# An attention and feed-forward block on eight cores: the second unit's maxima move between the first unit's scores, the end chain is planned with the rest, keys of two groups go in whole-length transfers, two rotation sums go to GpSimd

## The edit

The first list of maxima is cut to one unit, so that the second unit's are planned among the first unit's scores. The last unit's norm, transpose, projection, layer norms and turn are planned with everything else; the bias product of its projection is issued as an entry of its own behind "aturn", and no ring entry is issued between "proj" and "ln1" of that half. The weights of the plan are others. Keys of groups 2 and 3 are copied in transfers of 2048 columns instead of 1024. The sums of the rotated keys of chunks 2 and 3 are done by GpSimd, whose fills of the key tiles move and wait for `XN`. The scaling of w3 is planned on GpSimd as soon as the weights are split. The up projection waits for the high part of its input alone. The last layer norm and the store are done by halves of 128 rows: subtraction of the mean before the root, then a fused multiply and add.

```diff
 ORDER = [(0, 0), (1, 0), (0, 1), (1, 1), (2, 1), (3, 1), (2, 0), (3, 0)]
-KEYS_LOAD = [CH] + (G - 1) * [T // OWN]
-FIRST_UNITS = 2
+KEYS_LOAD = [CH, T // OWN, T, T]
+FIRST_UNITS = 1
...
-W = (0.167, 0.0, 7.063, 4.433, 0.167, 4.388, 0.678, 0.184, 1, 4.868, 0.154)
+W = (0.185, 0, 7.83, 8.635, 0.161, 5.907, 0, 0.156, 2, 0.959, 0.193)
...
+        if halves == HALVES and ("w3", 0) not in pool and t["pool"] + 1.26 <= until:
+            t["pool"] += 1.26
+            pool.append(("w3", 0))
...
-        if kind == "norm" and x == norm_before(1):
-            turns.append((end + hop, ("aturn", 1)))
+        if kind == "norm" and x in (norm_before(1), norm_before(0)):
+            turns.append((end + hop, ("aturn", ORDER[x][1])))
...
-            neg_row[e[1]] = 6.0 * e[1]
+            neg_row[e[1]] = 0.0
...
-        if turns:
+        held = ("proj", 0) in dve and ("ln1", 0) not in dve
+        if turns and not held:
             found.append((max(turns[0][0], free[ring % MRING]), "turn"))
...
         if not found:
             t["dve"] = max(t["dve"], later[0][0])
+            count = int((t["dve"] - t["pe"]) / 0.215)
+            if count > 0:
+                pe.append(("fill", count, st))
+                t["pe"] += 0.215 * count
             continue
...
-            t["dve"] = max(t["dve"], t["pe"] + hop) + (0.42 if kind == "max" else 0.4)
+            t["dve"] = max(t["dve"], t["pe"] + hop) + (
+                0.42 if kind == "max" else 0.4 if e[0] != "proj" else 1.1 if e[1] else 0.75)
...
+            if e == ("aturn", 0):
+                pe.append(("bias", 0))
+                t["pe"] += 0.42
...
-                if u < len(ORDER) - 1:
-                    turns.append((o_free, ("norm", u)))
+                turns.append((o_free, ("norm", u)))
-    ending = [("norm", len(ORDER) - 1), ("aturn", 0), ("proj", 0), ("ln1", 0), ("ln2", 0), ("turn", 0)]
-    pool += [("rstd", rstds), ("rstd", rstds + 1)] + [("half", n) for n in range(halves, HALVES)] + [("rstd", rstds + 2)]
-    return pe + [e for e in ending if e[0] not in VECTOR_ONLY], dve + ending, act, pool
+    assert halves == HALVES and ("w3", 0) in pool
+    return pe, dve, act, pool
...
             spread_keys(2, 0)
-            spread_keys(2, 1)
             load([(h2[:, :, :], h2_in.rearrange("(k p) n -> p k n", p=P), h2_loaded)])
             spread_keys(3, 0)
-            spread_keys(3, 1)
...
-            sp.wait_ge(out_ready, 1)
-            sp.dma_start(out_dram.rearrange("(j p) f -> p j f", p=P), yn[:, :, :]).then_inc(stored, 16)
-            sp.wait_ge(stored, 16)
+            for j in range(OWN):
+                sp.wait_ge(out_ready, j + 1)
+                sp.dma_start(out_dram[j * P:(j + 1) * P, :], yn[:, j, :]).then_inc(stored, 16)
+            sp.wait_ge(stored, 16 * OWN)
...
                 elif kind == "proj":
-                    pe.wait_ge(tail_loaded, 48)
-                    pe.wait_ge(ones_set, 1)
-                    nc.tensor.matmul(tile[:, 0:C], ones[:, :], bo[:, :], start=True, stop=False)
+                    if u:
+                        bias(u)
                     pe.wait_ge(ring_used, RING_INDEX["aturn", u] + 1)
                     last = nc.tensor.matmul(tile[:, 0:C], aT[:, u, :], wo[:, :], start=False, stop=True)
                 else:
                     pe.wait_ge(x2n_ready, 2 - e[1])
                     last = nc.tensor.transpose(tile[:, 0:P], yn[:, e[1], :], ident)
                 last.then_inc(ring_ready, 1)
+
+            def bias(j):
+
+                n = RING_INDEX["proj", j]
+                pe.wait_ge(ring_used, n - MRING + 1)
+                pe.wait_ge(tail_loaded, 48)
+                pe.wait_ge(ones_set, 1)
+                nc.tensor.matmul(ring_tile(n)[:, 0:C], ones[:, :], bo[:, :], start=True, stop=False)
...
-            firsts(8)
+            firsts(1)
...
+                if s >= len(SLOTS) + SRING:
+                    pe.wait_ge(exp_done, len(SLOTS))
+                elif s >= SRING:
...
-            rests = {("norm", len(ORDER) - 1): 2, ("aturn", 0): 2, ("proj", 0): 2, ("turn", 0): 14}
             for e in PE_ORDER[len(FIRST):]:
-                if e in rests:
-                    pe.wait_ge(exp_done, len(SLOTS))
-                    warm_up(rests[e], SBANK)
...
+                elif e[0] == "bias":
+                    bias(e[1])
...
-            pe.wait_ge(ring_used, RING_TILES)
+            pe.wait_ge(x2_high, OWN)
...
             for m in range(FT):
                 for a in range(2):
                     for n, (w, x) in enumerate(PAIRS):
+                        if x and m == 0 and a == 0:
+                            pe.wait_ge(ring_used, RING_TILES)
                         last = nc.tensor.matmul(PS[:, m, a * ROWS:(a + 1) * ROWS],
                                                 w12_parts[w][:, a, m * P:(m + 1) * P], XT2[x][:, :],
                                                 start=(n == 0), stop=(n == len(PAIRS) - 1))
...
             pe.wait_ge(w3_scaled, 1)
-            for k in range(FT):
-                pe.wait_ge(g2_done, k + 1)
-                for j in range(OWN):
+            for j in range(OWN):
+                for k in range(FT):
+                    if j == 0:
+                        pe.wait_ge(g2_done, k + 1)
                     last = nc.tensor.matmul(PS[:, 4 + j, 0:C], hC[:, k, j * P:(j + 1) * P], w3[:, k, :],
                                             start=(k == 0), stop=(k == FT - 1))
-            last.then_inc(y2_ready, 1)
+                last.then_inc(y2_ready, 1)
...
+            def k_sum(k):
+                cols = cols_of(k)
+                pool.wait_ge(k_turned, k + 1)
+                pool.wait_ge(r_turned, k + 1)
+                nc.gpsimd.tensor_tensor(K1[:, cols], K1[:, cols], K2[:, cols], ALU.add).then_inc(k_summed, 1)
+
...
+            key_ones(1)
             x_rstd(0)
             nc.gpsimd.memset(mpart[:, :, :, :, :], LOWEST).then_inc(mpart_set, 1)
-            x_rstd(1)
-            key_ones(1)
-            x_rstd(2)
+            pool.wait_ge(xn_vector, 1)
             pool.wait_ge(kp_ones, 1)
             key_ones(2)
+            x_rstd(1)
+            pool.wait_ge(xn_vector, 2)
+            pool.wait_ge(kp_ones, 2)
+            key_ones(3)
+            x_rstd(2)
             k_low_part(0)
             k_low_part(1)
             x_rstd(3)
             pool.wait_ge(pack_loaded, 16)
             nc.gpsimd.tensor_copy(V[:, 0, :, D:VW], const("real").unsqueeze(1).broadcast_to([P, H, 1])
                                   ).then_inc(v_ones, 1)
-            pool.wait_ge(kp_ones, 2)
-            key_ones(3)
+            k_sum(2)
             k_low_part(2)
+            k_sum(3)
             k_low_part(3)
...
             def y_root(n):
-                width = OWN if n == 2 * OWN else 1
                 pool.wait_ge(y_var, n + 1)
-                nc.gpsimd.tensor_tensor(rstd[:, 0:width], var[:, 0:width], nhalf[:, 0:width],
-                                        ALU.pow).then_inc(y_rstd, 1)
+                nc.gpsimd.tensor_tensor(rstd[:, n:n + 1], var[:, n:n + 1], nhalf[:, 0:1], ALU.pow).then_inc(y_rstd, 1)
...
-                elif n < 2 * OWN:
+                elif kind == "rstd":
...
-                    y_root(n)
+            for j in range(OWN):
+                y_root(2 * OWN + j)
...
-            def norm_stats(sources, tiles, n):
-
-                for src, j in zip(sources, tiles):
-                    last = nc.vector.bn_stats(stats[:, j, :], src)
-                last.then_inc(y_stats, 1)
+            def norm_stats(src, j, n):
+
+                nc.vector.bn_stats(stats[:, j, :], src).then_inc(y_stats, 1)
                 dve.wait_ge(y_stats, n)
-                for j in tiles:
-                    last = nc.vector.bn_aggr(mv[:, j, :], stats[:, j, :])
-                last.then_inc(y_aggr, 1)
+                nc.vector.bn_aggr(mv[:, j, :], stats[:, j, :]).then_inc(y_aggr, 1)
                 dve.wait_ge(y_aggr, n)
-                nc.vector.tensor_scalar(var[:, 0:len(tiles)], mv[:, tiles[0]:tiles[-1] + 1, 1], EPS, None,
-                                        ALU.add).then_inc(y_var, 1)
...
-                        n = LN_INDEX[e]
+                        n = LN_COUNT["proj", j]
                         dve.wait_ge(y_rstd, n)
                         dve.wait_ge(own_loaded, 16)
-                        nc.vector.scalar_tensor_tensor(out=Xown[:, j, :], in0=projected(j), scalar=rstd[:, 0:1],
-                                                       in1=Xown[:, j, :], op0=ALU.mult, op1=ALU.add).then_inc(sum_ready, 1)
-                        nc.vector.tensor_tensor(shift[:, j:j + 1], mv[:, j, 0:1], rstd[:, 0:1],
+                        nc.vector.scalar_tensor_tensor(out=Xown[:, j, :], in0=projected(j), scalar=rstd[:, n - 1:n],
+                                                       in1=Xown[:, j, :], op0=ALU.mult, op1=ALU.add
+                                                       ).then_inc(sum_ready if j else ring_used, 1)
```

(75 more changed lines are left out.)

## What the kernel has to compute

```python
x = x + ln(attn(ln(x)))        # q, k rotated; softmax(q k^T / sqrt(8) + causal) v; @ Wo.T + bo
x = x + ln(ffn(ln(x)))

def ffn(x):
    h = silu(x @ w1.T * s1) * (x @ w2.T * s2)
    h = gelu(h @ h1.T * s_h1)   # exact gelu
    h = gelu(h @ h2.T * s_h2)
    return h @ w3.T * s3
```

## Baseline

| quantity | value |
| --- | --- |
| time, median of 3 runs | 152.02 us (151.91 to 157.34) |
| the profiled execution's own time | 151.35 us |
| its span, slowest core | 149.5 us (cores 147.1 to 149.5) |
| TensorE products busy | 131.3 us (88%) |
| VectorE busy | 94.0 us (63%) |
| ScalarE busy | 69.2 us (46%) |
| GpSimd busy | 64.2 us (43%) |
| chain of waits, by engine | PE 39%, DVE 23%, issue 21%, ACT 7%, POOL 4%, DMA 3% |

### Its profile

One profiled execution on the slowest core, in us unless ns is written; L12 is line 12 of the kernel. 1 busy time (PEld: TensorE's weight loads), 2 busy tenths in 40 slices (PEclk: granted clock), 3 DMA queues, 4 the chain that ended last, 5 costly groups with the idle time before them and its releaser, 6 DMA issues.

```text
span 149.5 us, 3677 instructions; the slowest of 8 cores (147.1 to 149.5 us)
## 1 busy us (share of the span) xinstructions
PE 131.3 (88%) x1406; PEld 89.2 (60%) x1406; DVE 94.0 (63%) x255; ACT 69.2 (46%) x122; POOL 64.2 (43%) x115
## 2 busy tenths in 40 slices
PE   6998999997669999899999989999998993999950
PEld 2443774584257564566666756667875352999950
DVE  0358996895820399998798898787636345532123
ACT  2343589365034240196197097077754400576220
POOL 8045768222008389996996904001546014000010
PEclk9999999997555999999999999999997899599997
DMA  4999973482553793200000000000000000000001
GB/s 67 152 239 221 243 206 65 106 220 50 104 104 58 225 246 106 67 0 4 0 0 4 7 0 0 4 4 0 4 4 0 0 0 0 4 0 0 0 0 35
DMA packets 5761, 9.54 MB, mean 64 GB/s; under 512 B 945, under 2 KB 2482, under 8 KB 5746
## 3 DMA queue, kind: packets, MB, share of 16 engines
q1 hardware_dynamic: 5746, 9.32, 27.3%
HBM read 6.83 MB, written 0.13 MB: 47 GB/s over the span
## 4 chain that ended last, share of the span: by engine, by line
PE 39%; DVE 23%; issue 21%; ACT 7%; POOL 4%; DMA 3%; POOLq 1%; DVEq 0%; ACTq 0%
PE PS L642 8%; PE PS L618 7%; DVE added L1113 7%; PE PS L575 7%; DVE mpart L1116 6%; ACT PR L847 6%; PE PS L557 4%; PE PS L581 4%; DMA X<-in_x 3%; PE PS L509 3%; DVE XN L1005 1%; PE PS L538 1%; POOL rstd L893 1%; DVE stats L988 1%; DVE Q L1020 1%
## 5 line engine op out<-in xcount | busy, mean ns | idle before, releaser
L847 ACT ACTIVATE PR<-PS 128x1024 f32<-128x1024 f32 (+3 forms) x48 | 36.2, 811 | 28.6 <-PE PS L618 28.2
L1116 DVE TENSOR_REDUCE mpart<-PS 128x1 f32<-128x512 f32 x48 | 30.1, 682 | 9.3 <-PE PS L575 9.3
L575 PE MATMUL PS<-KP,QB 64*128 64x512 f32 x80 | 31.7, 499 | 1.2 <-DVE mpart L1113 0.6
L957 POOL TENSOR_SCALAR_AFFINE_SELECT PR<-PR 128x64 f32<-128x64 f32 x64 | 14.9, 259 | 35.2 <-ACT PR L847 35.0
L1113 DVE CUSTOM_DVE_ANT_0 added<-PS,maskb 128x512 f32<-128x512 f32 x32 | 22.1, 690 | 4.6 <-PE PS L575 0.3
L557 PE MATMUL PS<-warm 128*128 128x512 bf16 x82 | 23.8, 420 | 1.4 <-POOL warm L883 1.4
L618 PE MATMUL PS<-QB,KP 64*128 64x256 f32 (+3 forms) x192 | 22.6, 303 | 2.3 <-ACT PR L847 2.2
L642 PE MATMUL PS<-PR,values 128*32 128x128 f32 (+7 forms) x768 | 23.1, 258 | 0.6 <-ACT PR L847 0.6
L618 PEld LDWEIGHTS PS<-QB,KP 64*128 64x128 f32 x192 | 17.3, 196 | 6.0 <-ACT PR L847 5.0
L642 PEld LDWEIGHTS PS<-PR,values 128*32 128x32 f32 x768 | 16.7, 117 | 5.9 <-issue 3.8
L575 PEld LDWEIGHTS PS<-KP,QB 64*128 64x128 f32 x80 | 13.0, 191 | 12.1 <-DVE mpart L1116 3.6
(11 more groups left out here) (119 smaller groups left out, 187.3 us busy)
## 6 DMA issues: line engine op xcount, KB each, us to landing
h<-in_h SPq DMA_DIRECT2D x2, 1024.0 KB, 7.9
KP<-Khigh SPq DMA_DIRECT2D x24, 64.0 KB, 2.3
X<-in_x SPq DMA_DIRECT2D x4, 256.0 KB, 7.6
cos<-in_cos SPq DMA_DIRECT2D x4, 256.0 KB, 8.9
sin<-in_sin SPq DMA_DIRECT2D x4, 256.0 KB, 8.1
KP<-Klow SPq DMA_DIRECT2D x12, 64.0 KB, 2.4
w<-in_w SPq DMA_DIRECT2D x1, 512.0 KB, 8.1
w<-in_w SPq DMA_DIRECT2D x1, 256.0 KB, 4.1
```

The lines of the kernel that those rows point to most:

```text
L575: last = nc.tensor.matmul(tile, queries, KP[rows, g, c * CH:(c + 1) * CH], start=True, stop=True)
L847: nc.scalar.activation(PR[:, s % PRING, :, :, :].rearrange("p m (k b) c -> p (m k) (b c)", k=KPS)[:, :, 0:width], PS[:, bank:bank + PAIRS_ ...
L957: nc.gpsimd.affine_select(out=edge, in_=edge, pattern=[[0, PAIRS_G], [0, PAIR], [CORES, STEP]], base=CORES - 1, channel_multiplier=-1, com ...
L1116: nc.vector.tensor_reduce(dst, tile, AX.X, ALU.max).then_inc(ring_used, 1)
```

## On the chip

The kernel now needs 7.8% less time.

The changed kernel takes 144.41 us, median of four runs (140.86 to 147.95), against 154.68 (151.91 to 160.19) of the kernel before in the same comparison. The ratio is 0.922, 95% interval 0.906 to 0.938, about 140.1 against 152.0. (In two of the four runs, at 147.9, cores of one half of the chip show a mean clock of 0.83 to 0.86, and the ratio goes by undisturbed executions instead: two further ones of the changed kernel, 140.65 and 139.55, against 152.02 and 151.91 of the kernel before.) The profiled execution took 140.90 us with a span of 139.2 us on its slowest core; the other seven cores span 135.0 to 138.2.

A forecast was written before the change was run, and what follows sets the result against it. Where the change acts first, the kernel was taken to wait on order, not on work. From 152.0 us, 3.5 net at the start and 3.6 at the end came off, giving 144.9 us, range 141.4 to 148.6.

The forecast's parts named there:

- the order at the start: Before the first scores: only one unit's maxima ahead shrinks VectorE's 7.69 us hole to 2 or 3, about 5 us.
- TensorE's half clock: Around the first scores: with TensorE busy 35.1 of 38 us behind it, takes back 1.5 us of the start's gain.
- The lead lasts to the end of the maxima: From 60 to 98 us: VectorE busy 32.3 of 38 us, so a lead won before 51 should mostly last.
- What was feared: Scores, products and maxima make TensorE the limit at half clock longer; lead gone by 98 us, time stays at 152.5.
- The end chain: Last unit's output to up projection: transpose 1.5 us, write of yn 0.9, bias product and first products 0.4 + 0.3.
- the transpose no longer waiting behind the other half: At the end: last unit's output is copied by 116.25 but its transpose starts at 118.17; 1.5 us to win.
- the write of yn away from the scaling of w3: End chain: yn took 1.27 us beside GpSimd's scaling of w3, 0.35 for the earlier half; 0.9 us to win.
- the early bias and high part: End chain: bias product ahead of time, and first products before the low part; 0.4 + 0.3 us to win.
- The key path: Before the first scores: the waiting fill wins 0.8 us, sums on GpSimd bring the last keys 0.8 us later.
- the later fill: Key path: second two XN tiles took 1.78 us beside GpSimd's KP fill, first two 0.60; waiting wins 0.8 us.
- the slower sums: Key path: sums on GpSimd save VectorE 2 x 0.69 us but take 1.27 there; last keys 0.8 us later.
- The last layer norm and the store by halves: Kernel's end: normalizing and storing by halves fills part of VectorE's 0.82 us wait for the root; 0.5 us.

## Afterwards

### Why the prediction was right in direction, and 4 to 5 us short in size

The forecast was 144.9 us in a range of 141.4 to 148.6, for a kernel before at 152.0. Of the changed kernel's six executions four took 139.55 to 140.90 us, just below that range, and the ratio is 0.922 (0.906 to 0.938), so the gain is 11 to 12 us and not 7.1. That the median of the four runs compared, 144.41, lies so close to the forecast is luck: two of the four took 147.9 us and two 140.9.

**Main cause: the order at the start.** The step said that scores could begin near 37.5 us beside the second unit's maxima, that VectorE's 7.7 us hole would nearly close, and that some 3.5 us net would stay. The mechanism was right: first scores at 36.48 instead of 42.82 us, the third unit's maxima at 44.50 instead of 51.05. With both units' maxima put first again and all else as changed, the kernel took 146.87 us (0.964 of the kernel before, where the changed kernel has 0.922), and with that order alone changed in the kernel before, 146.35 us against 152.2. So the order is worth about 6 us of the time, over half of the result, and in the mean of the eight cores 7.6 and 7.5 us of the span. The mean is the safer figure: in the profiled execution of the second kernel the slowest core had fallen to half clock up to 60 us, had only 1.4 us of lead at the third unit's negation, and owes the rest of its 4.3 us to a clock that stayed up later on. The term was mis-sized: 3.5 us forecast, 6 to 7.5 measured.

**Its missing piece is the clock.** The forecast took TensorE's half clock between 34 and 52 us as a given that takes, with the denser work behind it, 1.5 us back. Before, all eight cores had a granted clock of 0.62 there. In the changed kernel three keep 1.00 and the others have 0.53 to 0.81, and the third unit's negation, which opens its scores, comes 3.85 us earlier than on the slowest core before where the clock is at 0.53, and 8.05 us where it is at 1.00. Filling TensorE's pauses with products that nobody reads tells the two apart. In the old order one core then had 1.00 up to 122 us and wrote that negation at 58.42 us, against 61.67 on the same core before: about 3 us by the clock. With the new order a core at 1.00 wrote it at 53.46: 5 us more by the order, and VectorE idled 5.96 us in the old order even at full clock. The time in the old order gained only 0.7 us, 0.996 (0.993 to 0.998) of before, because the fall came later on the slowest core, from 52 us on. In the new order six such products in TensorE's 1.4 us pause ahead of the last keys gave 137.29 us, 0.906 (0.902 to 0.910), with the cores at 134.6 to 135.8 us. What lets a core fall is open in part: filling that pause kept the clock up, but with the sums and fills of the keys put back the pause was only 0.78 us and seven of eight cores still fell to 0.81.
**The lead lasts to the end of the maxima.** Right: from the third to the last negation it takes 46.64 us before and 46.98 after. What was feared, that a denser TensorE (36.5 of 38 us busy instead of 35.1) takes the lead back, came to 0.34 us at most.

**Not forecast: the last value products.** From the last negation to the last copy of the output it takes 5.8 us in every kernel with the changed plan, also with the end chain put back by hand, and 7.06 before on seven cores; 7.06 too where only the start of the kernel before was changed. So it is 1.3 us by the new plan. The new weights and rough durations of the planner are what is left as its cause; they have no run of their own. Between the two slowest cores it is 2.0, because the slowest core before had a clock of 0.59 from 114 to 118 us. The prediction read the new weights as no term at all.

**The end chain.** Forecast: 1.5 us from the transpose no longer waiting behind the other half, 0.9 from the write of yn away from the scaling of w3, 0.7 from the early bias and high part: 3.1. Measured from the last copy of the output to the first up product: 2.2 between the slowest cores, of which 0.75 is the same clock fall of the one core before, and 1.45 on the other cores (9.59 to 8.14). The transpose begins 0.42 us after the copy began instead of 2.20 on that core and 1.45 on the others, so 1.0 to 1.8 of the 1.5 came; yn does take 0.35 instead of 1.27. But from the transpose to the first up product it takes 7.72 us instead of 8.14, so of the remaining 1.6 only 0.4 arrived. The trace shows where it went: the other half's layer norm now runs in between on VectorE, and the second turn, the transpose of yn at 117.91 us, starts 0.6 us after yn was written, at the end of twelve products that nobody reads, where before it was 0.15. With the chain written by hand behind the plan again the kernel took 144.87 us, 11.64 us from the copy to the up product on every core, and yn 1.27 us. That 1.27 is contention of VectorE with GpSimd: the same operation takes 0.35 when GpSimd does something else. The Trainium skill, page "SBUF — State Buffer", section "Who interferes with whom", says that VectorE, in its modes that use both pairs of ports, and GpSimd compete for a shared pair, that the one that issues first holds it for its whole instruction and the other is fully blocked; by that rule yn, which started 0.07 us behind the scaling, had to wait for it, and the trace agrees in that yn, 1.27 us long, ended 0.08 us after the scaling, 1.26 us long.

**The key path.** The forecast set 0.8 us won by the later fill against 0.8 lost by the slower sums. With both put back the kernel took 142.03 us, 0.930 (0.920 to 0.940), not resolved from the changed kernel's 0.922, and the first negation comes at 36.19 us in the mean against 36.15: nothing either way up to there, as forecast. The XN tiles did take 1.78 us again beside the fill. The longer transfers have no run of their own, but the whole key path can be bounded: the kernel before with only its order changed writes the third negation at 54.67 us in the mean of the cores, the changed kernel at 54.88.

**The last layer norm and the store by halves.** Forecast 0.5 us, measured 1.16 from the first w3 product to the end: VectorE's wait for the root fell from 0.82 to 0.28 us, and the first half's statistics start while TensorE still works on the second.

**Not forecast: the clock of the feed-forward part.** Before, all eight cores had 0.64 to 0.68 over its first 4.7 us, and the part took 15.98 us on the slowest; now the clock is 1.00 and it takes 14.58: 1.4 us. What decides this one is open. A pause of 1.69 us of TensorE ahead of it isn't enough: with the end chain put back by hand the pause was there and the clock stayed at 1.00. Nor does the program alone decide it: with only the order at the start changed, seven cores fell here and the eighth kept 1.00 and took 14.50 us.

### What to carry to other kernels

Where a better order takes a hole out of one engine, look at TensorE's granted clock of the stretch, core by core, and count the clock as part of the gain, not as a constant: here it was about 3 of 8 us on a core that kept it. Filling TensorE's pauses with products that nobody reads gave 0.7 us in the old order, where the fall came later on the slowest core, and about 2.4 us in the new one (0.922 to 0.906). Where the slowest of eight cores sets the time, a single core with a fallen clock is enough to lose most of a lead. Compare the mean of the cores beside the slowest: it showed the order's worth as 7.6 and 7.5 us from the two sides, where the times gave 6.4 and 5.9 with runs spread over 3.2 us.

### What the runs showed of the hardware

- The same program at the same pause (1.44 us of TensorE ahead of the last keys) kept a granted clock of 1.00 on some cores and fell to 0.5 for 17 us on another: third negation at 53.46 and 57.66 us in one execution. With the start alone changed, where that pause is 0.78 us, the core that fell for longest wrote it at 60.13, the ones that didn't at 52.6 to 53.1.
- The shorter pause did not protect: with 0.78 us seven of eight cores fell to 0.81 over 34 to 52 us, with 1.44 us five of eight to 0.53 to 0.81, and with the pause filled one to 0.96.
- In the old order products that nobody reads acted differently core by core: on one no fall up to 122 us, on four a shorter one (0.91 from 34 to 52 us), and on the slowest a later one: 1.00 from 34 to 52 us, then 0.79 and 0.50 up to 63.
- A GpSimd fill of 128x2048, which reads nothing, still held up VectorE's subtract and multiply on 128x128 tiles: 1.78 us for two instead of 0.60, the fill keeping its 1.80.
